# One-hots ahead of the sum over heads on VectorE, and one index wait for four steps on GpSimd, in a graph attention loop

## The chip, the cores and the metric

The kernel runs on one core of one Trainium2 chip. The metric is the device time of one execution in microseconds. A comparison takes the median of several executions.

## The reference

Two graph layers act on 6,250 nodes of 512 features with 106,250 edges, which are sorted by target node. The first is a weighted graph convolution with a linear layer behind it. The second, in which the change lies, is attention over edges:

```python
score = einsum('ehd,ehd->eh', K[src], Q[dst]) * scale      # 8 heads of 64
score = exp(clip(score, -5.0, 5.0))[..., None]
wV = segment_sum(V[src] * score, dst)
Z  = segment_sum(score, dst)
out = wV / (Z + 1e-06)                                      # then x + out, batch norm
```

## The kernel before, in words

Edges are cut into chunks of 128 (one edge per partition), and nodes into windows of 64 targets. A slot is a chunk paired with a window that it touches. The attention loop takes two slots per step: `PAIRS` = 464 steps, written as a hardware loop over turns of `TURN` = 8 steps with their places unrolled (`run_steps`, L27), a few steps peeled off at both ends. Each engine has its own function `step2` and runs its own share of several steps at once. `Item(turn, place, by, ...)` is the step `by` ahead of or behind the current one, `Item.wait` (its wait is L61) waits until a semaphore has counted that step, and `back=k` means the step k earlier, whose buffer is reused. The engines are coupled by semaphores alone.

For step n:

- **SyncE** loads the queries of each window into a ring (L616).
- **GpSimd** (L747) clips the scores of step n (`L755`), then gathers the K and V rows of the two slots of step n+3 from DRAM by two indirect DMAs (`gather_kv`, L742), whose descriptors the engine makes itself, and then multiplies the V rows of slot 0, heads 0 to 4, by their weights (L766, "message product"). The gathers wait for the indices (L757, `index2_ready`), and for both halves of the messages of step n-1, which free the buffer (L758, L759; `message1_ready` from ScalarE, `message0_ready` from GpSimd itself). L760 is a semaphore increment behind these waits. ScalarE copies indices for four steps at once (L888), so `index2_ready` counts once in four steps.
- **VectorE** (L1186) multiplies gathered K rows by queries in PSUM (L1203, "product"), adds slot 0 of step n-3 to the accumulator `att` (L1194, `add_tile(0)`), sums the product over each head (L1209, `score_ready`), adds slot 1 (`add_tile(1)`), and makes the one-hot matrices of step n+4 (L1217), comparing `column` (0 to 63) with the target of each edge, both in SBUF.
- **TensorE** turns the one-hots (L1438), spreads queries to edges (L1429) and sums messages into windows in PSUM (L1448).
- **ScalarE** copies turned one-hots (L878), takes the exponential (L894) and makes 11 of the 16 head messages of a step (L898).

The one-hots lie in a ring of 8 steps. The buffers of the gathered rows (`kv_in`) and messages are rings of 4.

Of the kernel before, what the change touches and what calls it, by code (L numbers as in the profile page):

```python
# [13 lines left out]
P = 128  # L14
CHUNK = P
WINDOW = P // 2
RING = 4
LONG = 16
f32, i32 = mybir.dt.float32, mybir.dt.int32
ALU = mybir.AluOpType  # L20
# [53 lines left out]
def build_program(nc, x, src, dst, edge_weight, W_gcn, b_gcn, W_fc, b_fc, Wq, Wk, Wv, gamma, beta, out):  # L74
# [14 lines left out]
    TURN = 8  # L89
    TS = NC + NW - 1  # L90
    TS += TS % 2
    PAIRS = TS // 2
# [16 lines left out]
    with ctx:  # L109
        def sb(name, shape, dt=f32):  # L110
            return ctx.enter_context(nc.sbuf_tensor(name, shape, dt))

        def sem(name):
            return ctx.enter_context(nc.semaphore(name))
# [19 lines left out]
        dst_in_window = sb("dst_in_window", [P, TS])  # L134
# [32 lines left out]
        column = sb("column", [P, P])  # L167
# [60 lines left out]
        onehot = c.take(TURN, 2, WINDOW)  # L228
# [53 lines left out]
        later = [c.take(groups, widest) for _ in range(2)]  # L282
# [111 lines left out]
        index2_ready = sem("index2_ready")  # L394
        kv_gathered = [sem(f"kv_gathered{r}") for r in range(TURN)]
        rows_cleared = sem("rows_cleared")
        onehot_ready = sem("onehot_ready")
# [10 lines left out]
        att_summed = sem("att_summed")  # L408
# [55 lines left out]
        def message_of(it, t, heads):  # L464

            to = message[:, it.r % RING, t, 0:heads, :]
            return (to[:, :, 0:DH], kv_in[:, it.r % RING, t, D:D + heads * DH].rearrange("p (h d) -> p h d", h=heads),
                    to[:, :, DH:DH + 1].broadcast_to([P, heads, DH]))
# [4 lines left out]
        def pair_columns(table, it):  # L473
            return table[:, it.n * 2:it.n * 2 + 2] if it.fixed else table[:, bass.ds(it.n * 2, 2)]

        def pair_scalar(table, it, t):
            at = it.n * 2 + t
            return table[:, at:at + 1] if it.fixed else table[:, bass.ds(at, 1)]

        def wait_tile(engine, sem, it, t, back=0):  # L480

            if not it.fixed or it.n >= back:
                engine.wait_ge(sem, it.n * 2 + (t + 1 - 2 * back))
# [50 lines left out]
        def slot_window(engine, it, t):  # L534

            at = it.n * 2 + t
            at = window_of[0:1, at:at + 1] if it.fixed else window_of[0:1, bass.ds(at, 1)]
            return engine.value_load(at, min_val=0, max_val=NW - 1)
# [134 lines left out]
        def _(pool):  # L673
# [67 lines left out]
            def gather_kv(it, t):  # L741
                pool.indirect_dma_start(  # L742
                    out=kv_in[:, it.r % RING, t, :], out_offset=None, in_=kv_dram,
                    in_offset=bass.IndirectOffsetOnAxis(ap=gather_rows[:, 2 * it.r + t:2 * it.r + t + 1], axis=0),
                ).then_inc(kv_gathered[it.r], 16)

            def step2(turn, place):  # L747
                ahead = Item(turn, place, 3, PAIRS, TURN)
                it = Item(turn, place, 0, PAIRS, TURN)
                if it.exists:  # L750
                    it.wait(pool, score_ready)
                    pool.sem_inc(pool_go, 1)
                    flat = score[:, it.r % 2, :, :]
                    limit = CLIP * DH ** 0.5
                    nc.gpsimd.tensor_scalar(flat, flat, limit, -limit, ALU.min, ALU.max).then_inc(clipped, 1)  # L755
                if ahead.exists:
                    pool.wait_ge(index2_ready, ahead.turn * (TURN // RING) + (ahead.r // RING + 1))  # L757
                    ahead.wait(pool, message1_ready, back=RING)  # L758
                    ahead.wait(pool, message0_ready, back=RING)  # L759
                    pool.sem_inc(pool_go, 1)  # L760
                    gather_kv(ahead, 0)
                    gather_kv(ahead, 1)
                if it.exists:
                    it.wait(pool, weight_ready)
                    it.wait(pool, att_summed, back=RING, per=2)
                    nc.gpsimd.tensor_tensor(*message_of(it, 0, POOL_HEADS), ALU.mult).then_inc(message0_ready, 1)  # L766

            run_steps(pool, PAIRS, 3, 0, step2, TURN)


# [194 lines left out]
        def _(dve):  # L965
# [220 lines left out]
            def step2(turn, place):  # L1186
                ended = Item(turn, place, -3, PAIRS, TURN)

                def add_tile(t):
                    window = slot_window(dve, ended, t)  # L1190
                    wait_tile(dve, att_summed, ended, t)
                    wait_tile(dve, att_added, ended, (t + 1) % 2, back=1 - t)
                    to = att[:, bass.ds(window * HALF, HALF)]
                    nc.vector.scalar_tensor_tensor(to, to, pair_scalar(same_window, ended, t), bank[:, 4 + t, 0:HALF],  # L1194
                                                   ALU.mult, ALU.add).then_inc(att_added, 1)

                it = Item(turn, place, 0, PAIRS, TURN)
                if it.exists:
                    it.wait(dve, weight_ready, back=2)
                    it.wait(dve, score_ready, back=2)  # L1200
                    it.wait_ring(dve, kv_gathered, 32)
                    it.wait(dve, queries_ready)
                    nc.vector.tensor_tensor(product[:, it.r % 2, :, :], kv_in[:, it.r % RING, :, 0:D],  # L1203
                                            bank[:, 2 * (it.r % 2):2 * (it.r % 2) + 2, :], ALU.mult).then_inc(product_ready, 1)
                if ended.exists:
                    add_tile(0)
                if it.exists:
                    it.wait(dve, product_ready)
                    nc.vector.tensor_reduce(score[:, it.r % 2, :, :].rearrange("p t h -> p (t h)"),  # L1209
                                            product[:, it.r % 2, :, :].rearrange("p t (h d) -> p (t h) d", h=HEADS),  # L1210
                                            AX.X, ALU.add).then_inc(score_ready, 1)
                if ended.exists:
                    add_tile(1)
                it = Item(turn, place, 4, PAIRS, TURN)
                if it.exists:
                    it.wait(dve, att_summed, back=TURN, per=2)
                    nc.vector.tensor_tensor(onehot[:, it.r, :, :],  # L1217
                                            column[:, 0:WINDOW].unsqueeze(1).broadcast_to([P, 2, WINDOW]),
                                            pair_columns(dst_in_window, it).unsqueeze(2).broadcast_to([P, 2, WINDOW]),
                                            ALU.is_equal).then_inc(onehot_ready, 1)  # L1220

            run_steps(dve, PAIRS, 4, 3, step2, TURN)


# [280 lines left out]
```

## Time and the profile before

| | |
|---|---|
| median of 3 runs | 3939.41 us (3934.51 to 3939.97) |
| the profiled execution | 3944.47 us, of which the span is 3942.7 us |
| busy in the span | PE 77%, DVE 61%, ACT 47%, POOL 59% |
| attention loop | about 1,855 to 3,695 us |
| TensorE's granted clock | 0.85 of full speed over the span, 0.99 to 1.00 in the attention loop |

The names are the profile's: PE is TensorE, PEld its weight loads, DVE VectorE, ACT ScalarE, POOL GpSimd; a q behind one means the engine's queue. The span is the time from the first to the last instruction in the profile. Each row of a group of instructions has its busy time, the mean duration and the idle time just ahead of it. A share of busy time over the whole span mixes stages; the attention loop is to be read by itself.

### The profile page before, as it was taken

What the parts mean: (1) busy time and instruction counts of PE and PEld (TensorE: products, weight loads), DVE (VectorE), ACT (ScalarE), POOL (GpSimd) and SP (SyncE); (2) the same over time, 40 slices, a digit from 0 to 9 for tenths busy, and PEclk for the clock granted to TensorE, in tenths of its full rate; (3) what the DMA queues carried; (4) which work ended last, traced back from release to release, by engine and by line L of the source; (5) the groups of instructions that cost most, each with busy time, mean ns of one, the idle gap of its engine ahead of it and who ended that gap; (6) DMA issues with size and microseconds to landing.
All of it is one profiled execution on the core that took longest, in us unless ns stands there. A gap on an engine that the chain in (4) does not pass through costs nothing. (4 is left out here: it accounts for less than half of the span.)

```text
span 3942.7 us, 76317 instructions
## 1 busy us (share of the span) xinstructions
PE 3046.3 (77%) x10864; PEld 1482.3 (38%) x10865; DVE 2424.8 (61%) x4216; ACT 1846.3 (47%) x7083; POOL 2310.9 (59%) x2824
## 2 busy tenths in 40 slices
PE   6848888878878888887888888888888888888660
PEld 4524444444444444443333333333333333333220
DVE  5532222222222222223898988898889888999889
ACT  2401111111111111112888888888888888888430
POOL 0134555555555555552777777777777777777525
PEclk9957777777777777777999999999999999999995
DMA  4413333333333333334888888888888888888628
GB/s 122 112 43 86 88 86 87 87 87 87 87 87 87 88 88 87 87 87 139 266 271 273 269 268 273 264 273 270 273 268 273 268 273 270 274 271 273 205 83 215
DMA packets 268500, 699.61 MB, mean 177 GB/s; under 512 B 41072, under 2 KB 89532, under 8 KB 267920
## 3 DMA queue, kind: packets, MB, share of 16 engines
q0 software_dynamic: 161792, 544.33, 43.7%
q1 hardware_dynamic: 106128, 150.31, 12.8%
q14 instruction: 554, 4.54, 0.4%
q8 instruction: 26, 0.43, 0.0%
HBM read 614.24 MB, written 80.24 MB: 176 GB/s over the span
## 5 line engine op out<-in xcount | busy, mean ns | idle before, releaser
L730 POOL DMA_INDIRECT arena<-xg_rows,gather_rows x880 | 840.0, 955 | 934.4 <-PE bank L1381 538.7
L898 ACT ACTIVATE arena<-arena 128x64 f32<-128x64 f32 x5104 | 1269.0, 334 | 15.1
L742 POOL DMA_INDIRECT arena<-kv_rows,gather_rows x928 | 903.0, 973 | 526.6 <-issue 455.9
L1429 PE MATMUL bank<-arena 128*128 x1856 | 928.4, 623 | 329.3 <-DVE arena L1203 228.4
L1381 PE MATMUL bank<-arena 128*128 128x128 f32 x1760 | 493.2, 398 | 300.5 <-issue 196.8
L1203 DVE TENSOR_TENSOR arena<-arena,bank 128x1024 f32<-128x1024 f32 x464 | 565.3, 1218 | 200.8 <-DMA arena<-kv_rows,gather_rows 125.2
L1429 PEld LDWEIGHTS bank<-arena 128*128 128x128 f32 x1856 | 316.6, 190 | 763.2 <-issue 763.2
L1369 PE MATMUL bank<-arena 128*128 128x512 f32 x1176 | 588.7, 663 | 0.7 <-ACT arena L836 0.7
L1209 DVE TENSOR_REDUCE arena<-arena 128x16 f32<-128x1024 f32 x464 | 561.8, 1211 | 0.1
L1163 DVE TENSOR_SCALAR arena<-column,att 128x128 f32<-128x128 f32 x880 | 254.0, 351 | 487.1 <-issue 304.4
L1448 PE MATMUL bank<-arena 128*64 128x260 f32 x3712 | 519.5, 398 | 8.7 <-DVE att L1194 7.1
L1381 PEld LDWEIGHTS bank<-arena 128*128 128x128 f32 x1760 | 339.5, 253 | 472.8 <-issue 471.7
L1194 DVE SCALAR_TENSOR_TENSOR att<-att,same_window,bank 128x260 f32 x928 | 441.8, 476 | 4.2 <-PE bank L1448 2.4
L843 ACT ACTIVATE gather_rows<-att 128x2 int32 (+1 forms) x440 | 85.1, 201 | 756.3 <-DMA arena<-xg_rows,gather_rows 419.9
L1137 DVE TENSOR_TENSOR arena<-arena,bank 128x512 f32<-128x512 f32 x49 | 33.7, 688 | 608.7 <-PE bank L1397 608.7
L1369 PEld LDWEIGHTS bank<-arena 128*128 128x128 f32 x1176 | 251.7, 219 | 362.9 <-issue 362.0
L766 POOL TENSOR_TENSOR arena<-arena 128x320 f32<-128x320 f32 x464 | 365.9, 789 | 12.6 <-ACT arena L894 1.1
L1448 PEld LDWEIGHTS bank<-arena 128*64 128x64 f32 x3712 | 222.4, 137 | 185.8 <-issue 81.7
L894 ACT ACTIVATE arena<-arena 128x16 f32<-128x16 f32 x464 | 107.2, 231 | 320.9 <-POOL arena L755 294.5
L1217 DVE TENSOR_TENSOR arena<-column,dst_in_window 128x128 f32<-128x128 f32 x464 | 241.7, 522 | 0.0
L849 ACT ACTIVATE arena<-bank,b_gcn_col 128x128 f32 x49 | 18.0, 368 | 468.1 <-PE bank L1386 468.1
L1438 PEld LDWEIGHTS bank<-ident,arena 128*64 128x64 f32 x928 | 104.4, 113 | 269.7 <-issue 269.6
(154 smaller groups left out, 2068.2 us busy)
## 6 DMA issues: line engine op xcount, KB each, us to landing
kv_rows<-arena SPq DMA_DIRECT2D x49, 512.0 KB, 2.8
arena<-in_x_dram SPq DMA_DIRECT2D x96, 256.0 KB, 2.8
arena<-kv_rows,gather_rows POOLq DMA_INDIRECT x928
arena<-xg_rows,gather_rows POOLq DMA_INDIRECT x880, 2.6
x_rows<-arena SPq DMA_DIRECT2D x98, 128.0 KB, 2.8
h_rows<-arena SPq DMA_DIRECT2D x98, 128.0 KB, 2.9
q_rows<-arena SPq DMA_DIRECT2D x49, 256.0 KB, 3.3
arena<-q_rows SPq DMA_DIRECT2D x98, 128.0 KB, 4.8
```

Source lines behind the costliest of these rows:

```text
L730: pool.indirect_dma_start(out=xg_in[:, 2 * it.r + t, :], out_offset=None, in_=xg_dram, in_offset=bass.IndirectOffsetOnAxis(ap=gather_rows[ ...
L742: pool.indirect_dma_start(out=kv_in[:, it.r % RING, t, :], out_offset=None, in_=kv_dram, in_offset=bass.IndirectOffsetOnAxis(ap=gather_row ...
L766: nc.gpsimd.tensor_tensor(*message_of(it, 0, POOL_HEADS), ALU.mult).then_inc(message0_ready, 1)
L898: last = nc.scalar.activation(message[:, it.r % RING, t, h, 0:DH], kv_in[:, it.r % RING, t, D + h * DH:D + (h + 1) * DH], ACT.Copy, scale= ...
L1163: last = nc.vector.tensor_scalar(onehot_w[:, 2 * it.r + t, :], column[:, :], pair_scalar(dst_in_block, it, t), pair_scalar(weight_of, it, ...
L1194: nc.vector.scalar_tensor_tensor(to, to, pair_scalar(same_window, ended, t), bank[:, 4 + t, 0:HALF], ALU.mult, ALU.add).then_inc(att_added, 1)
L1203: nc.vector.tensor_tensor(product[:, it.r % 2, :, :], kv_in[:, it.r % RING, :, 0:D], bank[:, 2 * (it.r % 2):2 * (it.r % 2) + 2, :], ALU.mu ...
L1209: nc.vector.tensor_reduce(score[:, it.r % 2, :, :].rearrange("p t h -> p (t h)"), product[:, it.r % 2, :, :].rearrange("p t (h d) -> p (t ...
L1369: last = nc.tensor.matmul(bank[:, 4 + i if i else 7, :], h1T[:, k * P:(k + 1) * P], w_qkv[:, k, i * D:(i + 1) * D], start=(k == 0), stop=( ...
L1381: last = nc.tensor.matmul(wide[:, bass.ds(block % GROUP * 512, P)], xg_in[:, 2 * it.r + t, :], onehot_w[:, 2 * it.r + t, :], start=False, ...
L1429: last = nc.tensor.matmul(bank[:, 2 * (it.r % 2) + t, :], onehotT[:, it.r % 2, t, :], q_ring[:, bass.ds(windows[t] % QR * D, D)], start=Tr ...
L1448: last = nc.tensor.matmul(bank[half * WINDOW:(half + 1) * WINDOW, 4 + t, 0:HALF], onehot[:, it.r, t, :], message_at[:, it.r % RING, t, hal ...
```

## The change

On VectorE, the one-hots of step n+4 are made between `add_tile(0)` and the sum over heads, where they stood behind `add_tile(1)`. On GpSimd, the wait for indices is kept only in steps in which the place of the step ahead in its turn is a multiple of `RING` = 4. The operations themselves and the numbers they count are unchanged.

```diff
                 if ahead.exists:
-                    pool.wait_ge(index2_ready, ahead.turn * (TURN // RING) + (ahead.r // RING + 1))
+                    if ahead.r % RING == 0:
+                        pool.wait_ge(index2_ready, ahead.turn * (TURN // RING) + (ahead.r // RING + 1))
                     ahead.wait(pool, message1_ready, back=RING)
                     ahead.wait(pool, message0_ready, back=RING)
...
                 if ended.exists:
                     add_tile(0)
+                later = Item(turn, place, 4, PAIRS, TURN)
+                if later.exists:
+                    later.wait(dve, att_summed, back=TURN, per=2)
+                    nc.vector.tensor_tensor(onehot[:, later.r, :, :],
+                                            column[:, 0:WINDOW].unsqueeze(1).broadcast_to([P, 2, WINDOW]),
+                                            pair_columns(dst_in_window, later).unsqueeze(2).broadcast_to([P, 2, WINDOW]),
+                                            ALU.is_equal).then_inc(onehot_ready, 1)
                 if it.exists:
                     it.wait(dve, product_ready)
                     nc.vector.tensor_reduce(score[:, it.r % 2, :, :].rearrange("p t h -> p (t h)"),
...
                 if ended.exists:
                     add_tile(1)
-                it = Item(turn, place, 4, PAIRS, TURN)
-                if it.exists:
-                    it.wait(dve, att_summed, back=TURN, per=2)
-                    nc.vector.tensor_tensor(onehot[:, it.r, :, :],
-                                            column[:, 0:WINDOW].unsqueeze(1).broadcast_to([P, 2, WINDOW]),
-                                            pair_columns(dst_in_window, it).unsqueeze(2).broadcast_to([P, 2, WINDOW]),
-                                            ALU.is_equal).then_inc(onehot_ready, 1)
```

## Rows read from the trace of the kernel before

**Rows 1.** Busy time by stretch: start:end, length, each engine's busy us, clock, DMA share, GB/s

```profile
0.00:1900.00 1900.00, 1479.88 (x4333) 821.16 (x4335) 597.17 (x1727) 342.09 (x1046) 885.09 (x949) 0.73 0.33 93
2400.00:2800.00 400.00, 329.39 (x1404) 140.05 (x1405) 354.96 (x502) 326.54 (x1330) 293.59 (x401) 0.99 0.83 269
```

**Rows 2.** Groups of instructions, 1,860 to 3,690 us: busy us, mean ns, idle before

```profile
L742 POOL DMA_INDIRECT arena<-kv_rows,gather_rows x918 | 893.5, 973 | 463.0 <-issue 452.5 <-DVE arena L1209 10.5
L1203 DVE TENSOR_TENSOR arena<-arena,bank 128x1024 f32<-128x1024 f32 x460 | 560.4, 1218 | 193.0 <-DMA arena<-kv_rows,gather_rows 122.9 <-PE bank L1429 43.7 <-ACT arena L894 22.9
L766 POOL TENSOR_TENSOR arena<-arena 128x320 f32<-128x320 f32 x460 | 363.0, 789 | 11.9 <-ACT arena L894 0.3
L1217 DVE TENSOR_TENSOR arena<-column,dst_in_window 128x128 f32<-128x128 f32 x457 | 240.0, 525 | 0.0
L755 POOL TENSOR_SCALAR arena<-arena 128x16 f32<-128x16 f32 x460 | 102.4, 223 | 10.3 <-DVE arena L1209 9.6 <-POOL arena L766 0.3
```

**Rows 3.** Waits, 1,860 to 3,690 us: who, for whom, us in total, times, longest

```profile
POOL arena L742 <- issue: 452.5, 910, 1.9
DVE arena L1203 <- DMA arena<-kv_rows,gather_rows: 122.9, 173, 2.5
POOL arena L742 <- DVE arena L1209: 10.5, 8, 1.9
POOL arena L755 <- DVE arena L1209: 9.6, 11, 1.6
```

**Rows 4.** Timeline of POOL: start us, us, instruction, idle before it

```profile
2607.29 1.01 POOL L742 DMA_INDIRECT arena<-kv_rows,gather_rows  x1 [0.62 <-issue]
...
2613.49 0.85 POOL L766 TENSOR_TENSOR arena<-arena 128x320 f32<-128x320 f32 x1
2614.32 0.19 POOL L755 TENSOR_SCALAR arena<-arena 128x16 f32<-128x16 f32 x1
2615.14 1.01 POOL L742 DMA_INDIRECT arena<-kv_rows,gather_rows  x1 [0.63 <-issue]
2616.45 0.94 POOL L742 DMA_INDIRECT arena<-kv_rows,gather_rows  x1 [0.30 <-issue]
2617.42 0.85 POOL L766 TENSOR_TENSOR arena<-arena 128x320 f32<-128x320 f32 x1
2618.25 0.19 POOL L755 TENSOR_SCALAR arena<-arena 128x16 f32<-128x16 f32 x1
2619.17 1.01 POOL L742 DMA_INDIRECT arena<-kv_rows,gather_rows  x1 [0.73 <-issue]
...
2635.17 1.01 POOL L742 DMA_INDIRECT arena<-kv_rows,gather_rows  x1 [0.73 <-issue]
```

**Rows 5.** Instructions by line: ns min/median/max, first and last start

```profile
L61 POOLq EVENT_SEMAPHORE  x63: 17/17/17, 2401.9 to 2793.2; - x63
...
L760 POOLq EVENT_SEMAPHORE  x100: 42/43/806, 2402.0 to 2796.6; - x100
...
L38 POOLq COMPARE_BRANCH  x1: 45/45/45, 2615.6 to 2615.6; - x1
...
L766 POOL TENSOR_TENSOR arena<-arena x460: 731/741/901, 1862.1 to 3687.1; 128x320 f32<-128x320 f32 x154
```

**Rows 6.** Timeline of VectorE with POOL's rows beside it

```profile
2613.03 0.73 DVE L1217 TENSOR_TENSOR arena<-column,dst_in_window 128x128 f32<-128x128 f32 x1
2614.01 1.22 DVE L1203 TENSOR_TENSOR arena<-arena,bank 128x1024 f32<-128x1024 f32 x1 [0.24 <-DMA arena<-kv_rows,gather_rows]
2615.54 1.21 DVE L1209 TENSOR_REDUCE arena<-arena 128x16 f32<-128x1024 f32 x1
...
2656.85 0.74 POOL L766 TENSOR_TENSOR arena<-arena 128x320 f32<-128x320 f32 x1
2656.96 0.79 DVE L1217 TENSOR_TENSOR arena<-column,dst_in_window 128x128 f32<-128x128 f32 x1
2657.55 0.25 POOL L755 TENSOR_SCALAR arena<-arena 128x16 f32<-128x16 f32 x1
...
3462.23 1.00 POOL L742 DMA_INDIRECT arena<-kv_rows,gather_rows  x1 [0.75 <-issue]
3462.63 0.28 DVE L1217 TENSOR_TENSOR arena<-column,dst_in_window 128x128 f32<-128x128 f32 x1
```

## The prediction

> **What bounds the kernel now.** I read the stretches first: the attention loop runs from about 1,855 to 3,695 us and fills every engine evenly, while the 1,900 us before it hold none of the changed lines [rows 1]. In the loop VectorE is busy 355 of 400 us, TensorE 329, ScalarE 327 and GpSimd only 294, so by busy time VectorE would be the bound. The groups of instructions and the waits say otherwise. GpSimd's gathers stand behind 463 us of idle time, nearly all of it "issue", that is, released by nothing the profile shows [rows 2, 3]. Its three groups (894 for gathers, 363 for messages, 102 for clips) and this idle time make 1,822 of the 1,830 us looked at, leaving some 8 to 20 us in which it waits for another engine. VectorE, in contrast, stands idle 193 us ahead of its products, 123 of them until gathered rows land. So GpSimd sets the pace, with its own work and its queue's.
>
> The timeline of GpSimd shows how [rows 4]. A step is: message product, clip, two gathers, message product. The clip is no link of the chain: the first gather waits (L759) for the message product of the step before on the same engine, and starts 0.80 or 0.90 us after that product's end, whether a clip lies between or not. 2613.49 + 0.85 = 2614.34, gather at 2615.14: 0.80. 2617.42 + 0.85 = 2618.27, gather at 2619.17: 0.90. Then come 1.01, 0.30 of issue, 0.94, 0.03 and 0.74 to 0.85 of message: 3.82 to 4.03 us a step. The loop's mean is 1,830 / 460 = 3.98, which is just the mixture.
>
> **Edit one, the waits.** The 0.10 between the two kinds of step is a queue instruction. Of 100 steps, 63 have an extra semaphore event at L61 ahead of the one at L760 [rows 5]: five of eight. In these steps three waits (indices, two messages) don't fit into L760's event, which then takes 43 ns on its own after the extra one; in the others the wait for the indices rides on the register operation ahead, done while GpSimd still computes, and L760's event is already standing and waiting when the message ends. The loop's branch is queued at 2615.6 [rows 5], and behind it the first five steps are slow (first gathers 2619.17 to 2635.17, each with 0.73 idle or its equivalent behind a longer clip) and the next three are fast [rows 4]. So the slow ones are places 0 to 4 of the turn of eight. The change keeps the wait where (place + 3) mod 4 is 0, in places 1 and 5. It frees places 0, 2, 3 and 4 of the extra event; 6 and 7 lose a wait that costs nothing, and 1 stays slow. That is 4 of 8 steps by 0.10 us: 58 turns x 0.40 = 23 us. Nothing is waited for less, since one count covers four steps. Bounds: 0 if the event's work is only moved into other register operations, 29 if place 1 gets fast as well. I take 23, because the fast steps show the form that a step with two waits left would have.
>
> **Edit two, the one-hots.** They cost VectorE 525 ns on average [rows 2] and 0.28 when nothing is in the way. They run at the end of VectorE's step, where GpSimd is at the end of its second gather and in the message. At 2656.96 a one-hot started 0.11 into a message of 0.74 and took 0.79, that is until 0.15 after it; the clip after that took 0.25 in place of 0.19. At 2613.03 one started in a second gather, waited to its end, ran its 0.28, and the message that followed took 0.85 [rows 4, 6]. So they hold each other up, and the second case lengthens GpSimd's chain by 0.11 us. Over the loop the message's mean is 789 ns against a median of 741 [rows 2, 5]: 0.048 x 464 = 22 us of chain.
>
> The new place is where the sum over heads starts now: 2615.54, or 0.40 after the first gather's start [rows 4, 6]. With the shorter steps this shifts 0.1 to 0.2 later (the product follows a gather two steps back), to 0.5 to 0.9 into a gather of 1.01. There the trace has a one-hot too: at 3462.63, 0.40 into a first gather, taking 0.28, with that gather at its usual 1.00 [rows 6]. So I expect one-hots of about 0.29, messages of 0.74 to 0.75, and 20 of the 22 us (a tenth for late steps, in which the one-hot falls into the second gather or later). Bounds: 0, if the collision only moves from message to second gather, and 27, from the least message (731) [rows 5].
>
> The Trainium skill ("SBUF — State Buffer", section "Who interferes with whom") has a rule against this: a VectorE instruction with two inputs in SBUF and a GpSimd instruction that reads SBUF exclude each other, and whichever comes second blocks until the other ends. The one-hot has two such inputs, and a gather reads its indices from SBUF. For the message the rows agree with it; the one-hot at 0.28 inside the first gather does not. What the rule would give is the third rival below.
>
> **What the move costs.** VectorE's sum now ends later by the one-hot, at most 0.28 us. The score's way round is: first gather at 2607.29, product at 2614.01 when its rows have landed, then the first addition, sum 2615.54 to 2616.75, clip at 2618.25 [rows 4, 6]. The gather is three GpSimd steps ahead, so the sum has 1.50 us of room here. Of that 0.28 goes to the one-hot and 3 x 0.10 to three shorter steps; 0.92 stays. In late steps there is no room: the clip and the gather waited for the sum 19 times in 460 steps, 20 us in all [rows 3], and these waits grow by up to 0.5 each (10 us) while some neighbours join. Against that VectorE has 0.24 us less work in each step, with which it catches up after a late landing. I take a loss of 10; bounds 0 and 25. The second addition moves back by as much; TensorE's next use of its bank lies behind queries and transposes, and isn't on the chain. The number of operations and transfers is unchanged.
>
> **Sum.** -23 - 20 + 10 = -33 us. The profiled execution took 3944.5 (span 3942.7 and 1.8 around it), so 3911.5 by its own time; it lies 5 above the median of the runs, 3939.4, which gives **3906**.
>
> **Rivals.**
> First, **only one part comes through**, or the score's way round takes back most: for instance the one-hot spreads over gap, second gather and message as late steps get more frequent. For it: VectorE's products already wait 123 us for rows. Price: 23 - 10 = 13 us, or 20 - 10: 3926 to 3929. Chance 0.14.
> Second, **no change**: DMA is the pace. Its engines are 83% busy in the loop [rows 1] and products wait for landings. Then shorter steps only make landings later by as much, and the time stays at 3939. Against it: GpSimd waited only some 20 us for what follows from landings, and 83% of 3.98 is 3.3 us a step. Chance 0.07.
> Third, **the one-hot is blocked by the gather**, to its end: from 0.4 to 0.9 it would last 0.1 to 0.6 longer, up to 0.9 in all. The sum would end up to 0.9 later. A room of 1.5 would still hold it, late ones not: I double the loss to 20, which gives 3916, inside the forecast's range. Chance 0.09.
> Fourth, **slower**, by the score's way round becoming the closed chain: gather to product 7.4 (it is 6.72 in [rows 4, 6]; 7.4 is a landing 0.7 later), product and addition 1.53, a one-hot that waits out most of a second gather 0.9, sum 1.21, on to the clip 0.1, clip to gather 0.92. That is 12.06 over three steps, 4.02 each, +0.04 x 464 = 19 us: 3958. It decides when the loop exceeds 3 x 3.98 = 11.94. With 6.72 and 0.28 it is 10.8. Chance 0.05.
> The forecast itself, 3888 to 3920, has the remaining 0.65, with a small part below 3888.
>
> **Range and chances.** Full gains and no loss give 3939 - 23 - 27 = 3889; the upper end takes in the first rival: 3930. Range 3887 to 3930. What a measurement of this kernel can tell is about 0.2%, 8 us. Faster by more than that 0.86, within it 0.08, slower 0.06.
>
> **What would show it.** In the profile after: the first gather 0.80 after the message in seven steps of eight and 0.90 in one; extra L61 events in some 13 of 100 steps in place of 63; message mean near 750, one-hot mean near 300; a loop step of 3.90 to 3.92. The waits of clip and gather for the sum grow from 20 to some 30 us; VectorE stands idle more. Wrong would be: events that stay, a one-hot mean over 450 (blocked by gathers), or clip waits beyond 50 us.

## The result and the profile after

The changed kernel takes 3924.6 us (median of 12 runs) against 3937.7 (12 runs) for the kernel before: a ratio of 0.9965, interval 0.9956 to 0.9974. That is 13 us faster, where 33 were predicted. The direction is right and the time lies in the range, but less than half of the gain came.

GpSimd's queue and messages came out as forecast. These are the groups of instructions of the changed kernel from 1,860 to 3,640 us, beside [rows 2] (L1204 is the product, L1211 the one-hot, L1217 the sum, L767 the message product):

```profile
L742 POOL DMA_INDIRECT arena<-kv_rows,gather_rows x902 | 881.0, 977 | 445.1 <-issue 429.9 <-DVE arena L1217 15.2
L1204 DVE TENSOR_TENSOR arena<-arena,bank 128x1024 f32<-128x1024 f32 x450 | 548.7, 1219 | 264.2 <-PE bank L1430 155.7 <-DMA arena<-kv_rows,gather_rows 73.5 <-ACT arena L895 32.9
L767 POOL TENSOR_TENSOR arena<-arena 128x320 f32<-128x320 f32 x450 | 336.0, 747 | 11.2
L1211 DVE TENSOR_TENSOR arena<-column,dst_in_window 128x128 f32<-128x128 f32 x450 | 142.8, 317 | 0.0
L755 POOL TENSOR_SCALAR arena<-arena 128x16 f32<-128x16 f32 x450 | 90.7, 202 | 33.2 <-DVE arena L1217 31.2
```

The message product fell from 789 to 747 ns and the one-hot from 525 to 317. What is new stands in the last column: the clip is kept waiting 33 us, 31 of them by the sum, and products wait 156 us for TensorE's queries where it was 44. The gathers' mean rose from 973 to 977, all of it in second gathers: 952 ns from 943 (over 1,860 to 3,640 us), and 48 of 440 took over 1.00 us, where one did before.

The queue's events, beside [rows 5], show the other half (400 us of the loop):

```profile
L61 POOLq EVENT_SEMAPHORE  x13: 17/17/17, 2414.8 to 2796.9; - x13
...
L761 POOLq EVENT_SEMAPHORE  x100: 42/312/1628, 2402.7 to 2797.0; - x100
```

There are 13 extra events in 100 steps, one turn place in eight, where there were 63. The event ahead of the gathers now has a median of 312 ns in place of 43: it stands waiting for the message, as in the three fast places of a turn before.

The waits of the same stretch, beside [rows 3] (who, for whom, us in total, times, longest):

```profile
POOL arena L742 <- issue: 429.9, 889, 1.9
DVE arena L1204 <- PE bank L1430: 155.7, 219, 2.9
DVE arena L1204 <- DMA arena<-kv_rows,gather_rows: 73.5, 83, 2.6
POOL arena L755 <- DVE arena L1217: 31.2, 39, 1.8
POOL arena L742 <- DVE arena L1217: 15.2, 13, 1.9
```

Clip and gather wait 46 us for the sum in 450 steps, 52 times; before it was 20 us in 460 steps, 19 times.

The timeline of VectorE and GpSimd, beside [rows 4] and [rows 6], in three places of the loop:

```profile
2436.14 0.94 POOL L742 DMA_INDIRECT arena<-kv_rows,gather_rows  x1 [0.30 <-issue]
2436.42 0.28 DVE L1211 TENSOR_TENSOR arena<-column,dst_in_window 128x128 f32<-128x128 f32 x1
...
2442.86 1.22 DVE L1204 TENSOR_TENSOR arena<-arena,bank 128x1024 f32<-128x1024 f32 x1 [1.39 <-PE bank L1430]
2443.99 0.94 POOL L742 DMA_INDIRECT arena<-kv_rows,gather_rows  x1 [0.30 <-issue]
...
2444.39 0.83 DVE L1211 TENSOR_TENSOR arena<-column,dst_in_window 128x128 f32<-128x128 f32 x1
2444.95 0.86 POOL L767 TENSOR_TENSOR arena<-arena 128x320 f32<-128x320 f32 x1
2445.15 1.21 DVE L1217 TENSOR_REDUCE arena<-arena 128x16 f32<-128x1024 f32 x1
...
2446.56 0.20 POOL L755 TENSOR_SCALAR arena<-arena 128x16 f32<-128x16 f32 x1 [0.74 <-DVE arena L1217]
...
2549.12 0.28 DVE L1211 TENSOR_TENSOR arena<-column,dst_in_window 128x128 f32<-128x128 f32 x1
2549.18 1.04 POOL L742 DMA_INDIRECT arena<-kv_rows,gather_rows  x1 [0.30 <-issue]
```

At 2436.42 a one-hot starts 0.28 into a second gather and nothing happens. At 2444.39 the product was late by 1.39 us, the one-hot therefore starts 0.40 into the second gather, waits to that gather's end (2444.93) and runs its 0.28. It is the old collision in the new place, and now the sum stands behind it: the clip waits 0.74 us, on GpSimd's chain, and the message is slowed to 0.86 besides. At 2549.12 a one-hot starts just before a second gather, which takes 1.04 in place of 0.94. The row of all one-hots of the stretch (ns min/median/max) shows a usual case and a tail:

```profile
L1211 DVE TENSOR_TENSOR arena<-column,dst_in_window x450: 274/283/915, 1865.2 to 3638.1; 128x128 f32<-128x128 f32 x150
```

The tail is 31 one-hots of over 0.35 us, held up by 15 us in all. Of those that started less than 0.30 into a second gather none of 57 was held; of those that started 0.40 or more into one all 18 were. And 31 of the 35 clips that came more than 0.2 us late, with 26 of their 31 us, stand right behind a held one-hot. Such steps were late before as well, so not all of the 26 is the one-hot's doing.

One more chain shows in this trace, which the prediction had ruled out. TensorE's queue (L538 are the reads of a step's two window numbers from SBUF, PE L1430 the queries):

```profile
2414.51 0.47 DVE L1195 SCALAR_TENSOR_TENSOR att<-att,same_window,bank 128x260 f32 x1
...
2417.08 1.98 PE L1430 MATMUL bank<-arena 128*128 x4 [1.06 <-DMA arena<-q_rows]
```

```profile
L538 PEldq FUSED_REGOPS  x4: 51/104/151, 2415.0 to 2416.3; - x4
...
L538 PEldq TENSOR_LOAD <-window_of x2: 299/300/300, 2415.2 to 2415.9; - x2
```

The second addition ends at 2414.98, and the queue starts its window reads at 2415.0: the last message matmuls of a step wait (through `att_added`) for the second addition of the same step, and only behind them does the queue read the windows. The next queries start at 2417.08, 2.1 us after the addition, take 1.98, and the product two steps on waits for them. (The row names the landing of the query rows, at 2416.75, as the last release; the queue itself was through its window reads only at 2416.5.)

### The profile page after: what moved, and what is told of

Same layout as the page of the kernel before. It is cut to its first block, busy times and chain, and to the rows that moved or that the text cites. A ratio compares the mean times of both kernels' runs of the same rounds, so it can differ in the third digit from the quotient of the medians.

```text
span 3923.3 us, 76028 instructions
## 1 busy us (share of the span) xinstructions
PE 3039.4 (77%) x10864; PEld 1480.5 (38%) x10865; DVE 2332.5 (59%) x4216; ACT 1846.2 (47%) x7083; POOL 2283.7 (58%) x2824
## 4 chain that ended last, share of the span: by engine, by line
issue 18%; POOL 16%; DVE 5%; PE 5%; DMA 4%; DVEq 1%; POOLq 1%; ACT 0%; SPq 0%; ACTq 0%
POOL arena L742 10%; POOL arena L767 6%; DMA arena<-kv_rows,gather_rows 4%; PE bank L1430 3%; DVE arena L1204 2%; DVE att L1273 1%; PE bank L1464 1%; POOL arena L755 1%; DVE arena L1217 1%; DVEq L538 1%; DVE arena L1245 1%; PE bank L1449 0%; POOLq L761 0%; POOLq L61 0%; DVE att L1195 0%
## 5 line engine op out<-in xcount | busy, mean ns | idle before, releaser
L1430 PE MATMUL bank<-arena 128*128 x1856 | 929.5, 624 | 315.1 <-DVE arena L1204 221.9
L1204 DVE TENSOR_TENSOR arena<-arena,bank 128x1024 f32<-128x1024 f32 x464 | 565.8, 1219 | 279.3 <-PE bank L1430 161.5
L1430 PEld LDWEIGHTS bank<-arena 128*128 128x128 f32 x1856 | 316.8, 190 | 749.1 <-issue 749.1
L1217 DVE TENSOR_REDUCE arena<-arena 128x16 f32<-128x1024 f32 x464 | 561.3, 1210 | 0.0
L767 POOL TENSOR_TENSOR arena<-arena 128x320 f32<-128x320 f32 x464 | 346.3, 746 | 12.5 <-ACT arena L895 1.0
L1439 PE MATMUL bank<-ident,arena 128*64 128x128 f32 x928 | 179.1, 275 | 6.2 <-DVE arena L1211 6.2
```

The source lines that it names most:

```text
L1430: last = nc.tensor.matmul(bank[:, 2 * (it.r % 2) + t, :], onehotT[:, it.r % 2, t, :], q_ring[:, bass.ds(windows[t] % QR * D, D)], start=Tr ...
L1439: last = nc.tensor.transpose(bank[0:WINDOW, 6 + it.r % 2, t * P:(t + 1) * P], onehot[:, it.r, t, :], ident[:, :])
```

## The experiments

Each ratio is to the kernel before, run on the same chip, with a 95% interval. "Thinned wait" is the first edit of the change. All profile stretches are 1,860 to 3,640 us.

### The two edits apart

```diff
+                    if ahead.r % RING == 0:
                         pool.wait_ge(index2_ready, ...)
```

> Only the index wait is thinned out; the one-hots stay behind the second addition. Theory A (the loss comes from VectorE's second addition, which the moved one-hot pushes back and for which TensorE's queue waits before it reads the next windows): nothing is moved ahead of that addition, so most of the 23 us of the four freed steps arrives, 3918 to 3924. Theory B (the loss comes from the sum over heads ending later, so that clips wait): the sum is not moved either, 3914 to 3920, with waits of the clip for the sum near the 10 us of before. Theory C (the extra event of the queue costs nothing): 3938. All of A and B expect 0.80 us from message to gather in seven steps of eight.

Measured 3898.2 us, ratio 0.9897 (0.9883 to 0.9912).

> Only the one-hots are moved; the wait for indices stays in every step. Theory A and theory B both expect messages of 747 ns (20 us of GpSimd time) less a loss, 3926 to 3934, because GpSimd's step stays longer by 0.05 us and so the other ring decides less often. Product waits for TensorE of about 110 us (44 before, 156 with both edits). If the move by itself loses, it is over 3938.

Measured 3934.0 us, ratio 0.9988 (0.9980 to 0.9997).

The thinned wait alone gives 40 us, more than both edits together, more than its 23, and more than theory A, B or C allowed. The 23 are there: from a message's end to the first gather GpSimd's mean fell from 884 to 835 ns. The difference stands in its messages:

```profile
L767 POOL TENSOR_TENSOR arena<-arena 128x320 f32<-128x320 f32 x457 | 343.9, 752 | 11.6
L1218 DVE TENSOR_TENSOR arena<-column,dst_in_window 128x128 f32<-128x128 f32 x457 | 255.6, 559 | 0.0
```

With a shorter step the one-hot at the end starts later against GpSimd, so that it is mostly the one that waits (559 ns, from 525), and the message goes through (752, from 789: 0.037 x 464 = 17 us). Up to 3,640 us, 159 of the kernel before's 447 one-hots start 0.3 us or more into a second gather and 230 inside a message; with the thinned wait it is 40 and 345 of 457. 23 + 17 = 40. So both gains that the prediction counted come with the thinned wait alone. The move on top of it takes 5 ns more from a message, 2 us, and makes the kernel 26 us slower. On GpSimd's chain this is 56 ns more from a message's end to the first gather (891, from 835: 26 us in 464 steps) and 12 ns more in second gathers (952, from 940: 6 us). By itself it takes 46 ns from a message (743 against 789), 21 us, of which 4 arrive.

### Which lateness costs: the order of VectorE's work

```diff
 product, add_tile(0)
-later one-hot, sum, add_tile(1)
+sum, later one-hot, add_tile(1)
```

> Thinned wait, and the order on VectorE is product, first addition, sum, one-hot, second addition: the sum is where it was before, the second addition is as late as in the changed kernel. Theory A: no gain over the changed kernel, 3920 to 3930, products wait for TensorE over 130 us. Theory B: the loss is gone, 3905 to 3912, clips wait under 12 us for the sum.

Measured 3932.8 us, ratio 0.9985 (0.9976 to 0.9994). The sum is where it was with the thinned wait alone and the time is 35 us worse. Theory B alone falls. The products waited 120 us for TensorE, and clips still waited 27 us for the sum, where the thinned wait alone has 8. The one-hot, now ahead of the second addition alone, took 521 ns on average, with 322 of 448 over 0.35 us.

```diff
-later one-hot, sum, add_tile(1)
+add_tile(1), later one-hot, sum
```

> Thinned wait, and the order is product, both additions, one-hot, sum: the second addition ends 1.4 us earlier than in the changed kernel, the sum 0.4 us later. Theory A: products wait for TensorE under 60 us; the time is 3905 to 3918, unless the sum's room is used up as well. Theory B: slower than the changed kernel, 3935 to 3960, clips wait over 60 us.

Measured 4018.1 us, ratio 1.0203 (1.0190 to 1.0216). Products waited 3 us for TensorE and clips 107 for the sum. The second addition also waited for the first here, 147 us in all, so the sum was later by more than the 0.4 of the expectation. Two more of this kind:

> Thinned wait, one-hots where the changed kernel has them, but the sum and the second addition change places: product, first addition, one-hot, second addition, sum. Against the changed kernel (3925) the second addition ends 1.1 us earlier and the sum 0.4 later. Theory A without B: 3895 to 3910. Theory B: over 3940, clips waiting over 60 us for the sum.

Measured 4000.0 us, ratio 1.0155 (1.0141 to 1.0169), clips waited 97 us.

> Thinned wait, order product, both additions, sum, one-hot at the end. The sum ends about 0.7 us later than with the thinned wait alone (one addition and the wait of the second addition for the first), the second addition 1.2 earlier, and no one-hot is ahead of either. Theory B at this size (the two orders with the one-hot too took 4000 and 4018): 3940 to 3985, clips waiting over 60 us. If it is under 3910, those two lost their time to the one-hot and not to the late sum.

Measured 3981.4 us, ratio 1.0109 (1.0095 to 1.0124), clips waited 86 us. With no one-hot ahead of either, the late sum alone costs 83 us over the thinned wait alone. A late sum is dear once its room is used up; a late second addition is a cost too.

### The price of 0.28 us in each place

A filler that nothing reads, with the thinned wait and the one-hot at the end, put in three places:

```diff
+                if it.exists:
+                    nc.vector.tensor_reduce(scale[:, it.r % RING:it.r % RING + 1], column[:, :], AX.X, ALU.add)
```

> The thinned wait alone (3898), with a filler of about 0.28 us in each of VectorE's steps behind the one-hot: a sum of 128 columns that nothing uses. It delays neither the sum nor the second addition, only the next product where VectorE has no idle time. This is the control of the next two; all theories: 3900 to 3915.

Measured 3892.0 us, ratio 0.9881 (0.9866 to 0.9896): below every expectation, and 6 us below the kernel without the filler. The two intervals overlap, so that this gain isn't certain.

> The same filler between the sum over heads and the second addition: the second addition is later by the filler, the sum is not. Theory A (ring through the second addition): 12 to 25 us over the control, with product waits for TensorE over 90 us. Theory B (the sum ending later): as the control within 5 us.

Measured 3897.2 us, ratio 0.9893 (0.9878 to 0.9908).

> The same filler between the first addition and the sum: both the sum and the second addition are later. Theory A: as the kernel with the filler between sum and second addition, within 5 us. Theory B: 12 to 25 us over the control, where the one with the filler behind the sum is not. Both at work: this one is the slowest of the three by over 8 us.

Measured 3901.4 us, ratio 0.9904 (0.9891 to 0.9918).

So 0.28 us ahead of the second addition cost 5 us, and ahead of the sum another 4. Each is near what the measurement can tell; the 9 together are clear of it (3897 to 3904 in all runs against 3891 to 3895). Both theories were too dear for this size. What was left was the kind of operation. The next kernel has a second one-hot operation as its filler ahead of the sum:

```diff
-                    nc.vector.tensor_reduce(scale[:, it.r % RING:it.r % RING + 1], column[:, :], AX.X, ALU.add)
+                    nc.vector.tensor_tensor(w_gcn[:, it.r % KT, :].rearrange("p (t w) -> p t w", t=2),
+                                            column[:, 0:WINDOW].unsqueeze(1).broadcast_to([P, 2, WINDOW]),
+                                            pair_columns(dst_in_window, it).unsqueeze(2).broadcast_to([P, 2, WINDOW]),
+                                            ALU.is_equal)
```

> The thinned wait alone (3898), with a filler between the first addition and the sum, as in the kernel of 3901, but a filler that is a second one-hot operation (two inputs in SBUF, into memory nobody reads) in place of a sum of columns. Theory E (the moved one-hot costs what it does because in late steps it is held up by GpSimd's gather and message ahead of the sum, and slows the gathers): 3915 to 3930, second gathers over 948 ns on average. Theories A and B (only the lateness of the second addition and of the sum by 0.28 us counts): 3899 to 3906.

Measured 3917.0 us, ratio 0.9948 (0.9935 to 0.9961): 16 us more than the column filler in the same place. First the column filler, then the two-input filler (ns min/median/max):

```profile
L1209 DVE TENSOR_REDUCE scale<-column x457: 269/277/282, 1862.0 to 3639.5; 128x1 f32<-128x128 f32 x153
```

```profile
L1209 DVE TENSOR_TENSOR w_gcn<-column,dst_in_window x452: 276/284/912, 1862.2 to 3639.9; 128x128 f32<-128x128 f32 x151
...
L742 POOL DMA_INDIRECT arena<-kv_rows,gather_rows x902 | 882.7, 979 | 427.4 <-issue 412.8 <-DVE arena L1215 14.6
```

The medians are the same. One has no tail at all; the other is held up to 0.9 us in some steps, and its gathers mean 979 ns, against 971 with the column filler. Clips waited 27 us for the sum, against 13. Theory E holds. Second gathers came to 953 ns from 941, which is 6 us in 464 steps, and 31 fillers of over 0.35 us were held up by 13 us in all. A held filler delays the sum and the second addition alike, and no run divides these 13 between the two; the kernel with the one-hot between sum and second addition, 35 us over the thinned wait alone where the column filler cost 5, shows that the second addition's share needn't be small.

> The changed kernel with the column-sum filler at the end of VectorE's step. Theory F (what is lost is that nothing at the end holds the next product back, so that steps get uneven; a filler there made the kernel with the thinned wait 6 us faster): 3905 to 3918. Theories A, B and E: 3925 to 3935, the filler adding work behind a late second addition.

Measured 3923.3 us, ratio 0.9958 (0.9946 to 0.9970): the changed kernel within 2 us, and just under the 3925 to 3935 of the other theories. Theory F falls, and the filler at the end costs nothing there either.

### Window reads ahead of the wait

```diff
-                    windows = [slot_window(pe, it, t) for t in range(2)]
+                    windows = loaded.pop(place, None) or [slot_window(pe, it, t) for t in range(2)]
...
+                it = Item(turn, place, 2, PAIRS, TURN)
+                if it.exists and place + 1 < TURN:
+                    loaded[place + 1] = [slot_window(pe, it, t) for t in range(2)]
                 it = Item(turn, place, -2, PAIRS, TURN)
```

> The changed kernel, with one more edit on TensorE: in seven of eight steps the two window numbers of the next step are read before the wait for the second addition, and not behind it. Theory A (the ring second addition, window reads, queries, product): the 2.13 us from the end of the second addition to the first query falls by up to 1.3, product waits for TensorE fall from 156 to under 60 us, and the time goes back to about that of the thinned wait alone, 3893 to 3905. Theory B (the later sum by itself): the sum is as late as before, 3920 to 3928.

Measured 3956.7 us, ratio 1.0058 (1.0044 to 1.0072).

> Thinned wait, one-hots at the end as before, window reads ahead of the wait for the second addition. Theory A: that ring has room already (products wait 35 us for TensorE without the edit), so only these waits can be had, 3885 to 3899. Theory D (GpSimd alone decides): unchanged, 3896 to 3901.

Measured 3914.3 us, ratio 0.9950 (0.9936 to 0.9963).

> The kernel before with the window reads moved ahead alone. GpSimd sets the pace there with 0.10 us more in five of eight steps. Theory A: -3 to -12 us, 3926 to 3935. If TensorE's ring already decided much of the time before the change: under 3915.

Measured 3951.8 us, ratio 1.0039 (1.0025 to 1.0053).

> Thinned wait, order product, first addition, sum, one-hot, second addition, and the window reads ahead. Without the reads ahead it took 3933. Theory A: the late second addition no longer matters, 3893 to 3908. If the time stays over 3920, what this order costs lies elsewhere.

Measured 3966.4 us, ratio 1.0079 (1.0065 to 1.0092).

All four lost time against the same kernel without the edit, 15 to 37 us by their ratios, and theory A's expectations missed. Two rows of stretches and two of TensorE's timeline, of the changed kernel with the reads ahead (in the stretches: busy us of PE, weight loads, DVE, ACT, POOL, then clock, DMA share and GB/s):

```profile
2300.00:2700.00 400.00, 344.25 (x1403) 137.50 (x1402) 335.03 (x501) 323.97 (x1319) 284.59 (x398) 0.97 0.82 268
...
2135.00:2138.50 3.50, 3.50 (x6) 1.25 (x6) 0.91 (x3) 2.94 (x14) 2.62 (x4) 0.55 0.86 283
```

```profile
2129.47 1.98 PE L1432 MATMUL bank<-arena 128*128 x4
...
2134.80 3.64 PE L1432 MATMUL bank<-arena 128*128 x4 [1.92 <-issue]
```

Product waits for TensorE fell from 156 to 74 us, as theory A had it. But TensorE now stood waiting for the second addition (353 us, from 44), and its granted clock was 0.96 to 0.97 over most of the loop, against 0.99 to 1.00 in the changed kernel (the other three with the reads ahead: 0.95 to 0.99). The second timeline row is such a place: after 1.92 us of idle time the queries of one step run at the lower level of 1.2 GHz (0.55 is the mean of the stretch) and take 3.64 us in place of 1.98. How the loss divides between clock and new waits was not tried. For theory A these kernels decide nothing.

### A kernel that beats both

```diff
+                if ahead.exists and ahead.r % RING == 0:
+                    pool.wait_ge(index2_ready, ahead.turn * (TURN // RING) + (ahead.r // RING + 1))
                 if it.exists:
                     it.wait(pool, score_ready)
...
                 if ahead.exists:
-                    if ahead.r % RING == 0:
-                        pool.wait_ge(index2_ready, ahead.turn * (TURN // RING) + (ahead.r // RING + 1))
```

> The thinned wait alone, and the two index waits that are left in a turn are put ahead of the clip, with the wait for the sum, where the queue's event has room. If the extra event of places 0 to 4 is what costs 0.10 us, place 1 is freed too: no extra L61 events in the queue, 0.80 us from message to gather in all places, 58 x 0.10 = 6 us, 3889 to 3895. If GpSimd doesn't decide any more: 3898.

Measured 3884.9 us, ratio 0.9863 (0.9849 to 0.9877), 13 us below the thinned wait alone. No extra event is left in the queue. The gain is twice the 6 us worked out for the one place. Messages of 745 ns, from 752, are 3 of the other 7; where the rest comes from is not shown.

## Why the prediction was right and wrong, point by point

**GpSimd sets the pace: right.** Freeing its queue in four steps of eight gave time at once, and freeing the fifth gave more.

**The thinned wait, -23 us: right in mechanism, too small in effect.** Extra events went from 63 to 13 in 100, as forecast. Alone it gave 40, because it also shifts the one-hot from the second gather into the message, where the one-hot is the one that waits.

**The move, -20 us in messages: the size was right, the owner wrong.** Messages came to 747 ns (forecast 744 to 750), but at 752 the thinned wait has nearly all of that without the move. The two gains were not to be added as if each edit earned its own. The sum still held, -23 - 20, and the loss had to carry the whole error.

**The loss, +10 with bounds of 0 and 25: this term failed.** It was 26 on top of the thinned wait; from 23 + 20 to the 13 measured, 30. The prediction let the 19 waits for the sum grow by up to 0.5 us each, from 20 to 30 us. They became 52 waits of 46 us, and the second gathers, for which it counted nothing, took 6 us more than with the thinned wait alone. The fillers price three parts: 5, 4 and 16. Their sum of 25 was measured over the kernel with a filler at the end (3892), with the one-hot still at the end as well, so that its nearness to 26 is partly luck. (1) The prediction said that the second addition moving back is "not on the chain". It is on one, of 2.1 us of window reads and 1.98 of queries, and 0.28 us there cost 5. (2) The late sum cost 4, less than the 10 worked out for it. (3) The largest, 16, is what it gave "a tenth for late steps" and no price: in a late step the one-hot meets the second gather, is held to its end, and holds the sum and the second addition behind it; where it starts just ahead of that gather, it slows the gather. The prediction counted these steps as lost message gain. In the changed kernel they are 31 of 450, held up by 0.48 us each on average, and behind them stand 26 of the 31 us that clips wait.

**The one-hot in a first gather isn't held up: right.** The 198 that started in one took at most 287 ns. In a second gather it depends on when it starts: at 0.28 nothing, at 0.40 held to the end. The Trainium skill's rule ("SBUF — State Buffer", "Who interferes with whom"), that the second to come of two such operations blocks until the other ends, agrees with the second case (0.83 us) and the message. The prediction took it that a gather, which reads its indices from SBUF, is such an operation all along; the 0.28 us in the first gather speaks against that. The third rival, built on this, priced a blocked one-hot on every step at 10 us more; blocked in 31 steps of 450, and with the slowed gathers, it cost some 16.

**The first rival** ("the score's way round takes back most", 3926 to 3929) came nearest to 3924.6. The time lies in the range because its upper end took in this rival, and not because the sum held. DMA as the pace (second rival) is out, since 40 to 53 us were to be had with the same transfers. The fourth, the score's way as the closed chain, is where the three orders with a later sum seem to have gone, by their clip waits of 86 to 107 us: 3981 to 4018. Their chains were not followed step by step.

## What to carry to other kernels

An operation moved ahead of two others is charged for both: for the one whose result is awaited and for the one behind it, whose reader may be a queue that does 2 us of work before it issues anything. Price an operation that can collide by its tail in late steps, not by its median, and put it behind what others wait for, where its delay is free. And where two edits act on the same meeting of two engines, run each by itself: here one of them had all the gain.

## What the runs showed of the hardware

- GpSimd's event ahead of the gathers never carries more than two waits in the attention loops of these traces; a third stands in an event of its own (63 of 100 steps, 13 with the thinned wait, none with the waits ahead of the clip). It costs 0.10 us (0.90 in place of 0.80 from message to gather) where the last wait is for the engine's own result, and nothing where it can be done while the engine computes.
- A VectorE operation with two inputs in SBUF that starts just before a second gather stretches it from 0.94 to 1.02 us at the median (60 cases in the changed kernel, 1.07 at most). A sum of columns in the same place leaves the gathers at 0.94 (62 cases) and is itself never held (269 to 282 ns over 457 of them).
- A filler of 0.28 us at the end of VectorE's step cost nothing: the median was 6 us lower, by overlapping intervals. Messages fell from 752 to 744 ns with it, which is 4 us.
- Window reads moved ahead of a wait in the changed kernel, with the matmuls unchanged, came with a lower mean clock of TensorE, 0.96 to 0.97 in place of 0.99 to 1.00, and in one place with queries of 3.64 us, in place of 1.98, after 1.92 us of idle time.
